# The six pieces of a weight slab, loaded through two DMA queues instead of one

**Trace summary.** One profiled execution on the slowest core, in us unless ns is written; L12 is line 12 of the kernel. 1 busy time (PEld: TensorE's weight loads), 2 busy tenths in 40 slices (PEclk: granted clock), 3 DMA queues, 4 the chain that ended last, 5 costly groups with the idle time before them and its releaser, 6 DMA issues.

```text
span 4296.9 us, 188933 instructions
## 1 busy us (share of the span) xinstructions
PE 4048.4 (94%) x87698; PEld 2292.4 (53%) x87698; DVE 3796.0 (88%) x2473; ACT 207.7 (5%) x656; POOL 6.6 (0%) x14
## 2 busy tenths in 40 slices
PE   3999999989999999799999998999999989999998
PEld 1555555555555555455555554555555545555554
DVE  4899999989999999699999998999999879999997
ACT  0000000000000000000000000000000000000000
POOL 0000000000000000000000000000000000000000
PEclk9999999999999999899999999999999999999999
DMA  8999999958999999389999994999999759999997
GB/s 286 375 419 417 419 418 417 419 206 351 419 418 418 419 417 419 146 351 418 419 417 419 418 400 163 414 418 419 418 418 419 310 206 411 419 418 417 419 417 289
DMA packets 193627, 1632.90 MB, mean 380 GB/s; under 512 B 23552, under 2 KB 36192, under 8 KB 89184
## 3 DMA queue, kind: packets, MB, share of 16 engines
q1 hardware_dynamic: 176304, 1616.98, 91.0%
q10 hardware_dynamic: 17200, 13.98, 1.4%
HBM read 1626.40 MB, written 4.47 MB: 380 GB/s over the span
## 4 chain that ended last, share of the span: by engine, by line
PE 92%; DVE 3%; issue 3%; ACT 2%; DMA 0%; POOL 0%; ACTq 0%; POOLq 0%; DVEq 0%
PE bank L534 36%; PE bank L559 33%; PE bank L573 15%; PE bank L546 5%; DVE wT L403 2%; PE bank L527 2%; ACT y_sb L332 2%; DVE fT L460 0%; DVE wT L449 0%; PE bank L505 0%; DMA slab<-f_scratch 0%; PE bank L611 0%; ACTq L318 0%; DVE sT L423 0%; DVE fT L417 0%
## 5 line engine op out<-in xcount | busy, mean ns | idle before, releaser
L403 DVE STREAM_TRANSPOSE wT<-slab 128x1536 f32<-128x1536 f32 (+2 forms) x2150 | 3629.7, 1748 | 186.6 <-PE bank L534 184.6
L534 PE MATMUL bank<-wT,fT 128*32 128x192 f32 (+1 forms) x34830 | 1776.3, 330 | 31.9 <-DVE fT L460 21.4
L534 PEld LDWEIGHTS bank<-wT,fT 128*32 128x32 f32 x34830 | 1128.5, 110 | 822.3 <-DVE wT L403 278.7
L559 PE MATMUL bank<-slab,sT 32*32 32x512 f32 x40960 | 1464.4, 598 | 13.9 <-issue 10.5
L559 PEld LDWEIGHTS bank<-slab,sT 32*32 32x32 f32 x40960 | 600.9, 103 | 620.3 <-issue 507.7
L573 PE MATMUL bank<-slab,sT 64*64 64x256 f32 (+1 forms) x10240 | 715.0, 398 | 0.0
L573 PEld LDWEIGHTS bank<-slab,sT 64*64 64x64 f32 x10240 | 416.7, 132 | 210.9 <-issue 131.7
L423 DVE STREAM_TRANSPOSE sT<-bank 128x384 f32<-128x384 f32 (+1 forms) x215 | 124.6, 580 | 217.9 <-PE bank L546 217.3
L546 PE MATMUL bank<-y_sb,fold_to 128*128 128x192 f32 (+1 forms) x860 | 197.0, 352 | 90.3 <-ACT y_sb L332 90.3
L332 ACT ACTIVATE y_sb<-bank 128x192 f32<-128x192 f32 (+1 forms) x215 | 71.0, 330 | 3608.5 <-PE bank L534 3608.5
L546 PEld LDWEIGHTS bank<-y_sb,fold_to 128*128 128x128 f32 x860 | 133.8, 189 | 170.8 <-ACT y_sb L332 170.8
(11 more groups left out here) (48 smaller groups left out, 58.7 us busy)
## 6 DMA issues: line engine op xcount, KB each, us to landing
slab<-w_pieces SPq DMA_DIRECT2D x808, 1536.0 KB, 12.7
slab<-w_left SPq DMA_DIRECT2D x202, 864.0 KB, 13.2
slab<-w_right SPq DMA_DIRECT2D x202, 768.0 KB, 14.5
x_rows<-xn_scratch ACTq DMA_DIRECT2D x202, 24.0 KB, 5.3
slab<-kept_pieces SPq DMA_DIRECT2D x4, 1024.0 KB, 25.6
slab<-xn_scratch ACTq DMA_DIRECT2D x3, 1024.0 KB, 12.7
f_scratch<-slab ACTq DMA_DIRECT2D x16, 81.0 KB, 1.9
slab<-f_scratch ACTq DMA_DIRECT2D x4, 324.0 KB, 5.4
```

The costliest lines, as they stand in the source:

```text
L403: nc.vector.transpose(to, of).then_inc(t_ready, 1)
L534: done = nc.tensor.matmul(y[k * B:(k + 1) * B], fT[:, block * B:(block + 1) * B], turned[:, i * rows:(i + 1) * rows], start=(0 < block < Q ...
L559: last = nc.tensor.matmul(g_bank[q][n * B:(n + 1) * B, :], sT[rows, at:at + B], piece_of(b, n)[rows, x * BANK:(x + 1) * BANK], start=first ...
```

**Timings so far.**

| what | before |
|---|---|
| time, median of 3 runs (lowest to highest) | 4299.79 us (4296.21 to 4300.3) |
| the profiled execution's own time, and its span | 4298.73 us, 4296.9 us |
| TensorE matmuls busy | 4048.4 us (94%) |
| VectorE busy | 3796.0 us (88%) |
| ScalarE busy | 207.7 us (5%) |
| bytes moved by DMA | 1632.90 MB, mean 380 GB/s |
| chain of work that ended last | TensorE 92%, VectorE 3%, issue 3%, ScalarE 2%, DMA 0% |
| queue q1 (SyncE's loads) | 1616.98 MB |
| queue q10 (ScalarE's loads and stores) | 13.98 MB |

**Computes.**

```python
y = jax.nn.relu(_conv(x, Wff, P))
flat_y = jnp.pad(y, ((0, 0), (0, 0), (P, P), (P, P))).reshape(B, -1)
flat_x = x.reshape(B, -1)
def step(fy, _):
    r = flat_x - fy @ W_exp.T
    e = jnp.sqrt(jnp.sum(r * r))
    grad = -(r / e) @ W_exp
    return (fy - LR * grad, e)
flat_y, energies = jax.lax.scan(step, flat_y, None, length=5)
opt = flat_y.reshape(B, C_OUT, HP, HP)[:, :, P:-P, P:-P]
return opt + _conv(x, Wbyp, 0)      # and x is added to this
```

**Modification.** Pieces 1, 3 and 5 of every reloaded slab are issued by ScalarE, on its own DMA queue; pieces 0, 2 and 4 stay with SyncE. ScalarE does this at the end of each of its steps that has a slab to follow, after the square, and waits for `main_done` or `last_done` at the same count as SyncE. The first loads of slabs 0 and 1 and of the kept part stay as they were.

```diff
             def load_slab(s, b, used):
 
+
                 sp.wait_ge(main_done, used)
-                for n in range(4):
+                for n in (0, 2):
                     load_piece(s, b, n)
                 sp.wait_ge(last_done, used)
-                for n in range(4, PIECES):
-                    load_piece(s, b, n)
+                load_piece(s, b, 4)
...
+            def load_odd(s, b, S):
+
+                for n in (1, 3, 5):
+                    act.wait_ge(last_done if n == 5 else main_done, S + 1)
+                    source = w_right[s] if n == 5 else w_pieces[s, n]
+                    nc.scalar.dma_start(piece_of(b, n), source).then_inc(landed[b][n], 16)
+
             def step(at, S, parity, b, x_next=None):
...
                 act.wait_ge(s_ready, S + 1)
                 nc.scalar.activation(squares[:, 0:xs * 2 * B], sT[:, 0:xs * 2 * B], ACT.Square,
                                      accum_out=energy[:, bass.ds(at, 1)]).then_inc(squared, 1)
+                if x_next is not None:
+                    load_odd(x_next, b, S)
```

**Outcome.** Slower: a run takes 7.4% more time than it did.

The changed kernel takes 4616.05 us (median of 4 runs, 4612.2 to 4616.73) against 4299.0 us before (median of 4 runs): a ratio of 1.0737, 95% interval 1.0718 to 1.0755, slower by 317 us. The profiled execution's span went from 4296.9 to 4614.6 us.

A forecast was written before the change was run, and what follows sets the result against it. It took TensorE and the DMA engines as both full, coupled through piece 0's arrival. Latency 1.9, pair 7.2 and turn-to-release 10.7 gave 19.8 to 20.2 us a step instead of 19.1, adding 130 to 210 us: 4465 us, range 4305 to 4570.

The forecast's parts named there:

- The direction, slower, and its mechanism: Whole kernel: slower, chance 0.77; pieces 0 and 1 share the engines and land together, so piece 0 first comes 3.6 us late.
- the backlog of the slab before: Pieces 4 and 5 still loading when a batch is issued; the stretched step drains them, up to 20.2 us with some left.
- the term for the landing of the pair: Start of each reloading step: about 1.9 us of latency plus 7.2 us for pieces 0 and 1 at 436 GB/s.
- The other term: From VectorE's turn of piece 0 to the next release of loads: 10.7 us, which is 11.1 less the slack.
- its 190 steps: About 190 of the 200 steps that reload, each charged 0.7 to 1.1 us more: 130 to 210 us.
- ScalarE's issuing costs nothing: End of ScalarE's step: it issues loads ahead of its next copy with about 2 us to spare, so no cost.
- The other side: Loads: piece 0 served first, or two queues move more; TensorE still sets the step, time stays 4300 us; same 0.18.

**Why the direction of the prediction was right and its size wrong.**

**Main cause.** Splitting the pieces over two queues changed the order in which they arrive. Pieces 0 and 1 of a slab shared the 16 DMA engines and landed together, 9.9 and 9.8 us after their issue, where one queue had landed piece 0 at 7.4 us and piece 1 at 11.1 (in the median of the steps in the middle of the passes, piece 0 came at 9.95 us instead of 6.55). A step starts with piece 0, and its early products release the buffer for the next loads, so the delay repeats: the step in the middle of a pass went from 19.1 to 20.5 us, and 175 such steps account for 263 of the 317 us. Two runs, and a control for the second, show that this is the cause. With a single queue and only the order turned round within each pair (1, 0, 3, 2, 5, 4) the kernel took 4662 us, more than the 4616 us of the change. With two queues that each carry half the columns of every piece, in order, it took 4328 us, against 4325 us for the same cut on one queue.

**The direction, slower, and its mechanism: right.** The prediction said that pieces 0 and 1 would travel and land together, that no bytes are added, that the backlog of the slab before would drain, and that the new step would be landing plus the time from the turn to the next release. The trace has all four in the middle of a pass: 9.9 and 9.8 us; 1632.90 MB in both kernels; 112 GB/s in the first 2 us of a step, against 417 GB/s on average before; and a chain of waits that runs DMA, turn, products, DMA, with 42% of the span in DMA. The Trainium skill, in "DMA: Bandwidth & Descriptors", section "Queues, rings and completion order", says that each DMA engine goes round-robin between the queue rows that it has work for. The trace agrees in the middle of a pass: the two pieces landed within 0.2 us of each other.

**The size: wrong, in the term for the landing of the pair.** The prediction made it 1.9 us of latency plus 7.2 us for two pieces at 436 GB/s, so 9.1 us, with up to 0.4 us of backlog. The trace shows 10.0 us to the turn. Two mistakes went into it. The rate was that of the best 4 us, while the mean of the step before was 417 GB/s; by it the pair takes 7.5 us, and the second pair landed 7.4 us after the first. And the start was priced by a store of 81 KB (1.9 us); what is left of 9.9 us beside the 7.4 of a pair is 2.5 us, of which the first 2 us at 112 GB/s are a part. By the landing of the pair 3.6 MB had been moved, 0.5 MB more than it has, so a part of the next pair came ahead of the last part of this one. The other term, 10.7 us from turn to release, measured 10.5. Landing and release give 20.5 us a step, not the 19.8 to 20.2 forecast: 1.4 us more than before, where 0.7 to 1.1 had been expected. With 1.4 us on its 190 steps the sum would have given 266 us; the other 50 us or so are what it left out.

**What the sum left out.** It charged every slow step alike. The two intervals between batches of loads that follow the kept part of each pass lost 37.5 us in all, 3.75 us each in the mean; some 13.5 us more were lost around the passes' ends. In the pass looked at, the queues were empty when the loads were issued (0 GB/s in the 4 us before), and yet piece 1 landed 10.5 us and piece 0 only 12.9 us after its issue. By then 4.9 MB had been moved, 1.7 MB more than the pair has. SyncE's queue, which carries piece 0, had started late. From 1050 to 1053 us ScalarE's queue (q10) moved 0.49 MB and SyncE's (q1) 0.01 MB (packets, MB, share of 16 engines):

```profile
q10 hardware_dynamic: 40, 0.49, 58.9%
...
q1 hardware_dynamic: 1, 0.01, 1.0%
```

In the first of the two intervals of every pass, SyncE's queue moved 0.09 MB or less in 3 us from the issue, and ScalarE's 0.59 to 0.70 MB; in the middle of a pass the medians were 0.25 and 0.38 MB. By the landing of piece 0, SyncE's queue had moved 2.10 MB, so a part of piece 2 too had come ahead of the last part of piece 0. Why SyncE's queue started late, and why the last part of piece 0 took so long, stays open.

VectorE waited 5.5 us, TensorE ran out of work, and its clock fell. The stretches of the changed kernel (after the length: time in which TensorE was busy with matmuls; last three columns: granted clock, DMA share, GB/s):

```profile
1060.00:1062.00 2.00, 1.06 (x6) 0.46 (x4) 0.00 (x0) 0.00 (x0) 0.00 (x0) 1.00 1.04 442
1062.00:1064.00 2.00, 0.00 (x0) 0.00 (x0) 0.54 (x1) 0.00 (x0) 0.00 (x0) 0.90 1.01 430
1064.00:1066.00 2.00, 0.70 (x12) 0.53 (x16) 2.00 (x3) 0.16 (x1) 0.00 (x0) 0.50 0.99 421
1066.00:1068.00 2.00, 2.00 (x44) 0.60 (x37) 2.00 (x2) 0.46 (x2) 0.00 (x0) 0.50 0.99 417
...
1070.00:1072.00 2.00, 2.00 (x56) 0.84 (x43) 2.00 (x2) 0.00 (x0) 0.00 (x0) 0.90 0.41 159
```

TensorE did 1.06 us of matmuls from 1060 to 1064 us, and the granted clock went from 1.00 to 0.50, the level of 1.2 GHz. It stayed there for 6.8 us, 5.1 us of them after the products had begun again at 1065.30. The first half of `product2`, which took 3.33 us in the chain elsewhere, took 5.04 us here. That interval was 25.8 us, against 20.6 before. In the middle of a pass, VectorE's wait of 2.5 us mostly left the clock at full speed. In 7 of the 175 steps it fell to 0.50 for 3.4 us; these are the 7 that took over 21.9 us, against a median of 20.55. Before the change the clock stayed at 1.00 in all of these intervals.

**ScalarE's issuing costs nothing: right.** Its last load of a step went out at 1126.83 and its next copy started at 1129.05. With every piece cut in two by columns and six loads a slab on ScalarE, two queues took 4328 us and one queue 4325.

**The other side, no change because the engines would serve piece 0 first or move more together: not seen.** Piece 0 landed with piece 1, and the rate was about 419 GB/s once both queues ran, against 417 before.

**What to carry to other kernels.**

In this kernel the DMA engines were already full (417 GB/s), and a second queue added no bytes per second (about 419 once it ran); it changed which transfer finished first. If the consumer takes the pieces in order and the first one gates the next release, keep them in that order on one queue. If there must be two queues, split every piece over both, by columns over all partitions, rather than giving whole pieces to each: here that took 4328 us, which won nothing over one queue but lost 28 us against the kernel before, not 317. To size such a loss, take the mean rate of the loop, and look for the places where a longer wait also lets TensorE's clock fall.

**What the runs showed of the hardware that was not expected.**

Cutting every load into its lower and upper 64 partitions, one half on each queue, lowered the mean rate from 380 to 242 GB/s with the engines busy for 96% of the span, and the kernel took 6768 us; cutting by columns over all 128 partitions, with rows half as long, kept 378 GB/s and 4328 us. The Trainium skill, in "SBUF — State Buffer", section "Door 1: The DMA port swizzle", says that DMA bandwidth depends on how many of 16 SBUF ports the partitions reach, and that partitions 64 apart lie on different ports; so each half would reach 8 of the 16. The measured fall goes that way, but the two halves together cover all ports, and no run here isolates the reason.
